# One routed-expert kernel on Trainium2: the last group's routing and the tile tables in another order

**Profiler page.** One profiled execution on the slowest core, in us unless ns is written; L12 is line 12 of the kernel. 1 busy time (PEld: TensorE's weight loads), 2 busy tenths in 40 slices (PEclk: granted clock), 3 DMA queues, 4 the chain that ended last, 5 costly groups with the idle time before them and its releaser, 6 DMA issues.

```text
span 215.8 us, 3402 instructions
## 1 busy us (share of the span) xinstructions
PE 159.0 (74%) x780; PEld 115.3 (53%) x780; DVE 145.6 (67%) x517; ACT 91.7 (42%) x310; POOL 132.8 (62%) x119
## 2 busy tenths in 40 slices
PE   3698997776898589767445999940799999970540
PEld 0355664445565366445324988730688888850430
DVE  0579999999999977997346686850156666622580
ACT  2324674444236522442344555630255666610280
POOL 6585469199545987385047755677646666661570
PEclk9999999998899958997555899996589999999597
DMA  5839400000000001001410151252533311115741
GB/s 160 228 84 372 193 27 15 12 2 10 0 10 19 25 14 39 25 26 52 99 35 32 55 123 55 86 160 77 147 105 94 89 54 46 49 36 162 244 138 53
DMA packets 18626, 17.56 MB, mean 81 GB/s; under 512 B 2880, under 2 KB 16192, under 8 KB 18480
## 3 DMA queue, kind: packets, MB, share of 16 engines
q1 hardware_dynamic: 16304, 12.66, 20.4%
q0 software_dynamic: 2304, 4.69, 6.6%
HBM read 10.62 MB, written 6.73 MB: 80 GB/s over the span
## 4 chain that ended last, share of the span: by engine, by line
PE 41%; DVE 23%; issue 11%; DMA 8%; ACT 8%; SPq 5%; POOL 2%; DVEq 0%; POOLq 0%; ACTq 0%
PE bank L725 8%; DVE prod L978 7%; PE bank L711 4%; PE bank L712 4%; PE bank L713 4%; DVE num L985 4%; PE bank L560 4%; PE bank L733 4%; PE bank L547 4%; ACT junk L804 3%; DMA zbuf<-pads 2%; DMA pl<-both 2%; PE bank L702 2%; ACT rows L812 1%; PE bank L761 1%
## 5 line engine op out<-in xcount | busy, mean ns | idle before, releaser
L511 POOL DMA_INDIRECT both<-yout,zin x39 | 37.4, 960 | 20.4 <-DVE yout L1255 17.1
L469 POOL DMA_INDIRECT zbuf<-rows,slot x32 | 31.2, 974 | 24.7 <-DVE slot L1122 16.6
L455 POOL TENSOR_TENSOR kv<-v,qk 128x1152 f32<-128x1152 f32 x16 | 35.0, 2188 | 12.5 <-DVE qk L952 12.4
L560 PE MATMUL bank<-kv,C 128*128 128x432 f32 (+1 forms) x96 | 36.4, 518 | 0.0
L725 PEld LDWEIGHTS bank<-w_l,actT 128*128 128x128 f32 x156 | 22.4, 201 | 8.3 <-issue 7.5
L725 PE MATMUL bank<-w_l,actT 128*128 x156 | 25.8, 291 | 1.1 <-ACT actT L903 1.1
L560 PEld LDWEIGHTS bank<-kv,C 128*128 128x128 f32 x96 | 18.5, 208 | 14.6 <-issue 13.5
L978 DVE TENSOR_TENSOR prod<-bank,qk 128x432 f32<-128x432 f32 (+1 forms) x48 | 24.1, 546 | 0.9 <-PE bank L560 0.8
L1255 DVE COPY yout<-bank 128x128 f32<-128x128 f32 x39 | 11.3, 290 | 17.8 <-PE bank L725 17.7
L711 PE MATMUL bank<-w_hi,zin_hi 128*128 x39 | 20.2, 519 | 3.9 <-DVE zin_lo L1240 3.9
L898 ACT ACTIVATE gelu<-bank 128x256 f32<-128x256 f32 x39 | 15.0, 385 | 16.4 <-PE bank L713 16.4
(11 more groups left out here) (137 smaller groups left out, 315.2 us busy)
## 6 DMA issues: line engine op xcount, KB each, us to landing
zin<-zbuf SPq DMA_DIRECT2D x39, 65.0 KB, 1.9
w_g<-in_gate_w SPq DMA_DIRECT2D x4, 512.0 KB, 6.2
pl<-both SPq DMA_DIRECT2D x8, 256.0 KB, 5.3
xTs<-in_xT SPq DMA_DIRECT2D x16, 64.0 KB, 2.4
w_l<-in_lin_w SPq DMA_DIRECT2D x1, 1024.0 KB, 9.5
out<-pl SPq DMA_DIRECT2D x8, 128.0 KB, 1.8
both<-yout,zin POOLq DMA_INDIRECT x39, 2.2
zbuf<-pads SPq DMA_DIRECT2D x8, 65.0 KB
```

What stands on the lines that cost most here:

```text
L455: pool.tensor_tensor(kv[:, s, :].rearrange("p (h e d) -> p h e d", e=HE, d=HD), a, b, ALU.mult).then_inc(kv_done, 1)
L469: pool.indirect_dma_start(zbuf, bass.IndirectOffsetOnAxis(ap=slot[:, g, r, j:j + 1].bitcast(U32), axis=0), rows[:, GROUP * g + j, r, :], N ...
L511: pool.indirect_dma_start(both, bass.IndirectOffsetOnAxis(ap=zin[:, b, D + 1:D + 2].bitcast(U32), axis=0), yout[:, b, :], None).then_inc(p ...
L560: pe.matmul(pre_ps[b][:, 0:c1 - c0], const("tri"), kv[:, s, c0:c1], start=True, stop=True)\
```

**Old kernel.**

- three runs: 217.81, 219.90, 220.21 us; median 219.9 us
- the profiled execution: 217.63 us, of which the span of its instructions is 215.8 us
- mean granted clock of TensorE: 0.882 of full speed
- TensorE matmul busy: 159.0 us (74%)
- VectorE busy: 145.6 us (67%)
- GpSimd busy: 132.8 us (62%)
- ScalarE busy: 91.7 us (42%)
- tile fetches `zin<-zbuf`: 39 of 65.0 KB, 1.9 us to landing

**Task.**

```python
var = jnp.mean(jnp.square(x), axis=-1, keepdims=True)
r_in = x * jax.lax.rsqrt(var + 1e-06) * jax.lax.rsqrt(128.) * router_scale
logits = jnp.dot(r_in, router_w)                      # 8 experts
probs = jax.nn.softmax(logits, axis=-1)
_, top_k_idx = jax.lax.top_k(logits, 2)               # the two best of each token
# combine = the two weights, renormalised, times per_expert_scale
gate0 = jnp.einsum('bld,ehd->bleh', x, gating_w[:, 0])
gate1 = jnp.einsum('bld,ehd->bleh', x, gating_w[:, 1])
act = jax.nn.gelu(gate0) * gate1
out = jnp.einsum('bleh,ehd,ble->bld', act, linear_w, combine)
# x = layernorm(x + out)
```

**Modification.** It moves steps of the last group's routing and parts of two tables to other steps of the tile loop, on all engines, and reorders one step ahead of the loop:

- TensorE: `turn_last_z` in step 1, `last_logits` in 2, `ranks` in 5 (before 3, 5, 8).
- ScalarE: `normalise` in step 0, `copy_last_zT` in 1, `copy_logits` in 2 (before 1, 4, 5).
- VectorE: `choose` in steps 3 and 4, three parts each; `weigh_and_place` in 6 and 7, three parts each; `cnt_i` in 7; `table(1)` in steps 2, 5 and 8, two parts each; `table(2)` in 9 to 14, one part each.
- GpSimd: the power for `elog` after one `place`, the last group's scatters after two more.
- SyncE: the wait for the padding moves into `fetch_phase(2)`, behind the wait for the table and the first eight look-ups.
- A second tile `base2` takes the last group's counts, since `table(1)` reads `base` of the group ahead in part 0 and the later parts now run between the last group's steps.
- In VectorE's last step of the attention stage, whose nine `between` calls hold `weigh_and_place` of the group ahead (the third), the mean of the last chunk and four parts of the last group's variance stood between these parts and now follow them. GpSimd's `roots(last)`, which needs the variance, stands in its queue behind the first two scatters of the third group, which need `slot`.

```diff
--- before.py
+++ after.py
@@ -41,7 +41,7 @@
 PHASES = len(QUOTA) - 1
 MOST = max(b - a for a, b in zip(QUOTA, QUOTA[1:]))
 CUM0 = 4
-POW_AT, ROWS_AT = 5, 7
+POW_AT, ROWS_AT = 1, 3
 NSPARE = TILES - FULL
 PADS = E + NSPARE
 ROW = D + 2
@@ -157,6 +157,7 @@
         pe_of = sb("pe_of", [P, K, GROUP])
         w12 = sb("w12", [P, K, GROUP])
         base = sb("base", [P, E])
+        base2 = sb("base2", [P, E])
         pos12 = sb("pos12", [P, K, GROUP, E])
         slot = sb("slot", [P, GROUPS, K, GROUP], I32)
 
@@ -397,6 +398,8 @@
                 sp.wait_ge(table_done, p + 1)
                 for k in ahead:
                     look_up(k)
+                if p == PHASES - 1:
+                    sp.wait_ge(padded, 16 * (E + 1))
                 for g in (range(0, 2), range(2, 3), range(3, 4))[p]:
                     sp.wait_ge(scattered[g], 16 * K * GROUP)
                 for k in ahead:
@@ -415,7 +418,6 @@
                 at = sp.snap(end, min_val=0, max_val=SPARE - P)
                 sp.dma_start(zbuf[bass.ds(at, P), :], pads[:, e, :]).then_inc(padded, 16)
             sp.dma_start(zbuf[SPARE:, :].rearrange("(b p) r -> p b r", p=P), pads[:, E:, :]).then_inc(padded, 16)
-            sp.wait_ge(padded, 16 * (E + 1))
             fetch_phase(2)
 
             for b in range(BUFS):
@@ -735,11 +737,11 @@
                 mm.then_inc(actTp_done, 1)
 
             def beside(k):
-                if k == 3:
+                if k == 1:
                     turn_last_z()
+                if k == 2:
+                    last_logits()
                 if k == 5:
-                    last_logits()
-                if k == 8:
                     ranks(last)
 
             pe.wait_ge(w_lo_done, E)
@@ -904,11 +906,11 @@
                   .then_inc(actT_done, 1)
 
             def beside(k):
+                if k == 0:
+                    normalise(last, ahead)
                 if k == 1:
-                    normalise(last, ahead)
-                if k == 4:
                     copy_last_zT()
-                if k == 5:
+                if k == 2:
                     copy_logits(last)
 
             tiles(ac, (0, split_zin), (1, gelu_gate), (2, copy_actT), beside=beside)
@@ -1104,7 +1106,7 @@
                        by_rank(rank_of(g)[:, 0:GROUP * E].rearrange("p (c e) -> p c e", e=E)), ind12[:, :, :, :],
                        ALU.mult, last=1)
                     st.ready()
-                    ve.tensor_copy(base[:, :], rank_of(g)[:, GROUP * E:]).then_inc(rank_used, 1)
+                    ve.tensor_copy((base2 if is_last(g) else base)[:, :], rank_of(g)[:, GROUP * E:]).then_inc(rank_used, 1)
                 if i == 3:
                     ve.wait_ge(elog_done, g + 1)
                     ts(A["esum"], A["elog"], 1.0, None, ALU.add)
@@ -1148,7 +1150,7 @@
                 top = cum[3][:, CUM0:]
                 if i == 0:
                     st.ready()
-                    st.did(ve.scalar_tensor_tensor(out=nt_i[:, :], in0=base[:, :],
+                    st.did(ve.scalar_tensor_tensor(out=nt_i[:, :], in0=(base2 if p == PHASES - 1 else base)[:, :],
                                                    scalar=float(P - 1 if p == PHASES - 1 else 0), in1=const("ebase"),
                                                    op0=ALU.add, op1=ALU.subtract))
                     tt(moved[:, :], done_rows[:, p, 1:], done_rows[:, p, 0:E], ALU.subtract, last=1)
@@ -1200,16 +1202,11 @@
                     if isinstance(g, int) and g == 0 and m == 0:
                         mask_state(0, 0)
                     for i in range(9):
-
-                        if route == 3 and i == 2:
-                            mean(g, GROUP - 1, GROUP)
-                        if route == 3 and i == 5:
-                            mean_and_variance(g, 4)
-                        if route == 3 and i == 6:
-                            mean_and_variance(g, 5)
-                            mean_and_variance(g, 6)
-                            mean_and_variance(g, 7)
                         between(i)
+                    if route == 3:
+                        mean(g, GROUP - 1, GROUP)
+                        for i in (4, 5, 6, 7):
+                            mean_and_variance(g, i)
 
             groups(ve, step)
             last = GROUPS - 1
@@ -1219,20 +1216,22 @@
                 if k == 0:
                     shifts_of(last)
                     normalise_behind()
-                if k in (1, 2, 3):
-                    table(1, 2 * k - 2)
-                    table(1, 2 * k - 1)
-                if k in (5, 6, 7):
-                    choose(last, 2 * k - 7)
-                    choose(last, 2 * k - 6)
-                if k in (9, 10, 11):
-                    weigh_and_place(last, 2 * k - 16)
-                    weigh_and_place(last, 2 * k - 15)
-                if k == 11:
+                if k in (3, 4):
+                    choose(last, 3 * k - 6)
+                    choose(last, 3 * k - 5)
+                    choose(last, 3 * k - 4)
+                if k in (6, 7):
+                    weigh_and_place(last, 3 * k - 16)
+                    weigh_and_place(last, 3 * k - 15)
+                    weigh_and_place(last, 3 * k - 14)
+                if k == 7:
                     ve.wait_ge(rank_used, GROUPS)
-                    ve.tensor_copy(cnt_i[:, :], base[:, :]).then_inc(cnt_done, 1)
-                if 11 <= k < 17:
-                    table(2, k - 11)
+                    ve.tensor_copy(cnt_i[:, :], base2[:, :]).then_inc(cnt_done, 1)
+                if k in (2, 5, 8):
+                    table(1, 2 * (k // 3))
+                    table(1, 2 * (k // 3) + 1)
+                if 9 <= k < 15:
+                    table(2, k - 9)
 
             def rest_zin(k, b):
                 ve.wait_ge(zin_hi_done, k + 1)
```

**Predicted.** TensorE bounds the kernel, with a 10.02 us hole before tile 17. Terms of -2.8 (start), +3.3 (late `table(1)`) and -2.5 (behind tile 17) give -2.0: 217.63 becomes 215.6, 217.9 on the median, range 216.6 to 219.2.

**After the run.** The edit saved 1.2% of the run time.

The changed kernel takes 0.988 of the time before (95% interval 0.984 to 0.992), which is -2.7 us of 218.6. The ratio compares the executions near the fastest of each kernel, which are only 7 of the changed kernel's twenty (215.25 to 217.45 us, the other thirteen 218.58 to 220.63), while 19 of the twenty of before lie within 1.5% of its fastest. Over all twenty of each, the means are 218.23 and 218.81 us (0.997) and the medians 218.77 and 218.59, so over all executions a gain isn't shown. The mean granted clock goes with the split: 0.889 to 0.897 in the six fastest executions of the changed kernel, 0.867 to 0.881 in the thirteen. The profiled execution took 217.45 us, with a span of 215.6.

The account below looks back on a forecast made before the run.

Parts of the forecast that it names:

- `slot` 2.8 us earlier, `root` with it: Before the tile loop: `weigh_and_place` no longer waits behind the mean, so `slot`, `root` and `normalise` come 2.8 us earlier.
- X - root of 20.8 us: Steps 0 to 8: X, the end of `table(1)`, comes at 130.6 us, with VectorE setting the pace in steps 4 to 8.
- Tile 9 4.8 us behind X, a hole of 6.6: Look-ups, fetch and landing after `table(1)` ends take 4.8 us; tile 9 starts at 135.4, TensorE standing 6.6 us.
- The clock lost at tile 9 for 2.6 us: The hole at tile 9 outlasts 5.3 us at the high clock, so tiles behind it are charged 2.6 us.
- Tile 17 at 153.2 by the table, the padding just ahead: Tile 17: `table(2)` ends at 148.4 and sets the start at 153.2; the padding chain alone would give 152.8.
- Scatters no bound: GpSimd: the last group's eight scatters end at 138.8, land by 141 and bind nothing; later `place` calls catch up.
- One loss of the clock, not two: Tile 17: the 2.9 us hole keeps the clock, so tiles 17 and 18 take 3.05 us, not 5.53.
- the second loss: Rival: the 2.9 us hole at tile 17 costs the clock again, price 2.6 us, median 220.5; chance 0.22.
- The faster rival, VectorE not the bound in steps 4 to 8: VectorE's blocks slide into waits, so `table(1)` ends at TensorE's pace near 128.0; median 215.3, chance 0.10.
- The slower one, a clock low through the crowded start: Clock low until tile 9, so the end of `table(1)` and all behind come 4.8 us later; median 222.7, chance 0.07.

Follow-up runs that it names:

- e1: The kernel before with only the mean and variance of the last chunk moved behind `weigh_and_place`; ratio to before 0.984.
- e7: The changed kernel with the wait for the padding put back ahead of the table wait and the look-ups; ratio to before 0.994.
- e2: The changed kernel with the mean and variance of the last chunk put back where they stood; ratio to before 1.014.
- e11: The changed kernel with `table(1)` in steps 2, 4 and 6 instead of 2, 5 and 8; ratio to before 0.981.
- e5: The changed kernel with extra unused matmuls on TensorE, seven ahead of tile 9 and three ahead of tile 17; ratio to before 0.987.
- e4: The changed kernel with `table(1)` moved to steps 0, 1 and 2 from 2, 5 and 8; ratio to before 0.952.
- e9: The changed kernel with seven extra unused matmuls on TensorE ahead of tile 9 alone; ratio to before 0.992.

**Why the prediction was right, and where not.**

The forecast was -2.0 us, 217.9 on the median and 0.991 in ratio; measured were -2.7 us, within its own range (216.6 to 219.2 against 219.9: 0.985 to 0.997). Step by step, forecast against the profiled execution:

- *`slot` 2.8 us earlier, `root` with it.* Right: `root` started 2.26 us earlier in the clock of the trace, 3.0 against the mean of the last chunk. e1 has it alone, and all of it reached the end.
- *X - root of 20.8 us.* 19.5, and 18.5 to 21.6 in the other traces. Of the 1.3 us in the profiled execution, 0.5 lie ahead of 120.6, where `choose` 5 ends, and 0.8 in steps 4 to 8: I gave them 10.05 us at VectorE's pace, and they took 9.2, to 129.82. VectorE did lead there, idle for 0.7 us of the 9.2 behind TensorE, but its blocks were shorter than my sum. What I took as fixed was the moment of the clock's rise, 4.8 us behind the first dense work; counted from `root`, it rose after 4.6 us in e7, 6.5 in the changed kernel and 11.9 in e2.
- *Tile 9 4.8 us behind X, a hole of 6.6.* 5.2 and 6.54. The fetch went out 3.05 us behind X, not 2.7; it needed 2.15 to land.
- *The clock lost at tile 9 for 2.6 us.* Tiles 9 and 10 took 5.67 us, 2.7 over 2 x 1.475. The price was right, its reason not: I had read from the hole of before that the clock holds for 5.3 us without work, and here it fell 2.0 us into the hole, at 130.5.
- *Tile 17 at 153.2 by the table, the padding just ahead.* 153.24. The table ended at 148.5 (148.4 forecast). The padding in e7, issued 0.4 us later, landed at 148.8, so it would have been ahead by a little, as said (e7 lost 1.2 us and not 2.7).
- *Scatters no bound.* Right: the last started at 136.77, the next call was a `place` at 138.04.
- *One loss of the clock, not two.* This step failed. I gave the second loss 0.22 and called it a rival since the only hole between full tiles in a row was ten us long. Tiles 17 and 18 took 4.81 us, 1.86 over the forecast: the clock fell 3.8 us after the last matmul of tile 16, when tile 17 was already running. In all eight traces with a hole of 2.3 to 3.8 us at tile 17 left unfilled the clock was lost, for 1.7 to 2.7 us. Of its price I had 2.6; behind short holes it is mostly 1.7 to 1.9. None of the eight kept the clock, so no trace shows executions of both kinds, with and without this loss.

So the second loss took back 1.9 us of the 2.0 in the profiled pair, which differ by 0.18 us only, and yet the ratio is -2.7 us. What the difference comes from is argued here and not shown: it must lie in what the pair doesn't share with the other executions. `root` starts between 109.77 and 112.45 us in the eleven traces of kernels whose attention stage has slots first, and X - root varies by 3 us. The profiled execution of before, 217.63, was near the fast end of its 20 (217.16 to 221.12); that of the changed kernel, 217.45, stood seventh of its 20 (from 215.25), the slowest of those that make up the ratio. Against the medians of all twenty, 218.77 and 218.59, a forecast of -2.0 us would not have fitted. The sum made against one execution was thus better than its parts: its second loss was missing, and its start was charged at the slow side of the middle. That the forecast fits is in part a cancellation, and so luck.

The faster rival, VectorE not the bound in steps 4 to 8, fell: tile 8 started at 126.34 and VectorE wrote `tile_r` only at 129.60, though in 9.2 us and not 10.05. The slower one, a clock low through the crowded start, is half seen: in e2 it was low for 12 us behind `root` and X came 2.1 us later than in the changed kernel, not 4.8.

**What to carry to other kernels.**

When an order is rearranged, look for the step that moved the other way: here each part meant to help did (slots -3.6 us alone, look-ups -2.4 alone), and the table left behind them gave more than half of it back. A queue that serves two phases in turn, as SyncE's does, makes an early result worthless behind a late one; ending `table(1)` in step 2 was worth 3.6% where the whole change was worth 1.2% by the same ratio. And a short hole in TensorE's work, of 2.3 us or more here, costs another 1.7 to 2.7 us in slow matmuls, so close the last two microseconds too.

**What the runs showed of the hardware that was not expected.**

Holes of 2.3 to 3.8 us between back-to-back matmuls took the clock from 1.00 to 0.50 in eight traces of eight at tile 17, and one of 2.80 us in e11 at tile 9 did so too; a hole of 1.08 us and the 1.02 us left in e5 did not. Nothing was run between 1.1 and 2.3 us. The fall is not tied to the start of a hole: it came 2.1 to 3.8 us after the last matmul in those eight, 2.0 us after it at tile 9 of the changed kernel, and 5.1 us after it in the kernel before. So a price can fall wholly on the work that follows: in the stretch of the 2.6 us hole the clock is granted at 1.00, and at 0.64 in the 4.8 us behind it. In e4 and e9 it fell while the hole was still open, was granted at 0.50 for the 6.0 us behind it, and cost 2.7 us. And the same instructions behind `root` took 18.5 to 21.6 us, in step with when the clock rose, which one filler matmul didn't change.

The large padding DMA (455 KB) kept SyncE for 1.30 us in the kernel before and 0.43 to 0.47 us in all the others; it landed 4.7 to 5.7 us after its issue in the five traces whose chain of waits shows it (e7 4.66, e9 5.06, e5 5.38, before 5.39, e1 5.69).
